# A five-engine kernel of cross attention, a selective scan and a quantized FFN: the steps between the last residual sum and the first scan of the second half in another order

### What does this kernel compute?

```python
# x: (8, 64, 256), ctx_768: (8, 1601, 192)
x = x + xattn(layernorm(x), ctx_768, Wq, Wk, Wv, Wo, bo)    # 16 heads of 64

def attn(x, norm_w, x_proj_w, dt_proj_w, dt_proj_b, A_log, D, out_proj_w):
    xn = x * rsqrt(mean(x * x) + 1e-6) * norm_w
    delta_lo, Bs, Cs = split(xn @ x_proj_w.T, [16, 80])
    dt = softplus(delta_lo @ dt_proj_w.T + dt_proj_b)
    A = -exp(A_log)                                          # (256, 64)
    h = exp(dt[..., None] * A) * h + dt[..., None] * b[:, None, :] * x[..., None]   # 64 tokens, one after the other
    y = einsum('mdn,mn->md', h, c)
    return (y + xn * D) @ out_proj_w.T

x = x + attn(layernorm(x), ...)
x = x + mx_fp6(layernorm(x)) @ mx_fp6(weight).T + bias       # blocks of 32, one scale each
```

### Which lines change?

On VectorE and ScalarE the two rows of the normalization are taken apart: row 1 first, row 0 in the skip term's steps (`skip` 0 and 1), which now stand behind dta and behind the low part of the dtx columns. The low part of B (`b_low`) stands behind the whole of row 1's Newton step; before, it stood ahead of that step's second half. On TensorE the turning of the FFN weight (`fw`) goes from between the turns of part 0 into the wait ahead of the last `project_v`, the turns 4 and 5 go behind `dtx_cols`, and there is less filler at four places. GpSimd takes `seed` 0 ahead of `dta` 1. The scratch of the normalization and the FFN weight exchange their PSUM banks (2 and 4). Cut to its core:

```diff
@@ -286,13 +286,13 @@
-    dt1, zabs1, rnew1 = ps_pair(misc, 0), ps_pair(misc, 1), ps_pair(bank[2], 0)
+    dt1, zabs1, rnew1 = ps_pair(misc, 0), ps_pair(misc, 1), ps_pair(bank[4], 0)
     xw1, xD1 = ps_pair(bank[0], 0), ps_pair(bank[3], 1)
-    ve1, step1 = (bank[2][:, P * k:P * k + 2 * NLAST].rearrange("p (h q) -> p h q", h=2) for k in (2, 3))
+    ve1, step1 = (bank[4][:, P * k:P * k + 2 * NLAST].rearrange("p (h q) -> p h q", h=2) for k in (2, 3))
     turn_ps = [[bank[2 * h][:, 0:P] if p == LAST else bank[1][:, P * h:P * h + P] for h in range(2)] for p in range(NP)]
...
     idle_ps = {b: bank[b][:, 3 * P:4 * P] for b in (0, 1, 2)}
-    fw_ps, c_ps, out_ps, var_ps, fT_ps = bank[4], bank[5], bank[3], bank[6], bank[1]
+    fw_ps, c_ps, out_ps, var_ps, fT_ps = bank[2], bank[5], bank[3], bank[6], bank[1]
     mean_bank = bank[4]
@@ -697,8 +697,8 @@
                 tail(LAST, "b_diag", i)
+            tail(LAST, "seed", 0)
             tail(LAST, "dta", 1)
-            tail(LAST, "seed", 0)
             tail(LAST, "b_diag", 2)
@@ -805,12 +805,17 @@
                         act.wait_ge(s_ms, p + 1)
-                        act.activation(rlog[:, 1, 0:n], ms_ps[p], ACT.Ln, bias=eps1_c[:], scale=1.0 + RMS_EPS).then_inc(s_rlog, 1)
-                        act.activation(rlog[:, 0, 0:n], ms_ps[p], ACT.Ln, bias=eps_c[:]).then_inc(s_rlog, 1)
-                        act.wait_ge(s_rlog, 2)
-                    else:
-                        act.wait_ge(s_var, p + 1)
-                        link(act.activation(rlog[:, :, 0:n], ve[:, :, 0:n], ACT.Ln))
+                        if i == 1:
+                            act.activation(rlog[:, 1, 0:n], ms_ps[p], ACT.Ln, bias=eps1_c[:], scale=1.0 + RMS_EPS).then_inc(s_rlog, 1)
+                            act.wait_ge(s_rlog, 1)
+                        else:
+                            act.wait_ge(s_var, p + 1)
+                            act.activation(rlog[:, 0, 0:n], ve[:, 0, 0:n], ACT.Ln).then_inc(s_rlog, 1)
+                            act.wait_ge(s_rlog, 2)
+                        act.activation(rguess[:, i, 0:n], rlog[:, i, 0:n], ACT.Exp, scale=-0.5).then_inc(s_rsq, 1)
+                        return
+                    act.wait_ge(s_var, p + 1)
+                    link(act.activation(rlog[:, :, 0:n], ve[:, :, 0:n], ACT.Ln))
                     act.activation(guess, rlog[:, :, 0:n], ACT.Exp, scale=-0.5).then_inc(s_rsq, 1)
@@ -949,17 +954,19 @@
                 copy_oT(t)
+                if t == TILES - 1:
+                    tail(LAST, "fw", 0)
                 copy_ao(t)
...
             tail(LAST, "xdt", 0)
+            tail(LAST, "rsqrt", 1)
+            tail(LAST, "scale", 0)
+            tail(LAST, "b_high", 0)
+            tail(LAST, "softplus", 0)
+            tail(LAST, "scale", 1)
+            tail(LAST, "seed_decay", 0)
             tail(LAST, "rsqrt", 0)
-            tail(LAST, "b_high", 0)
-            tail(LAST, "scale", 0)
-            tail(LAST, "scale", 1)
-            tail(LAST, "softplus", 0)
-            tail(LAST, "fw", 0)
-            tail(LAST, "seed_decay", 0)
             tail(LAST, "dtx_low", 0)
@@ -1093,10 +1100,10 @@
                         dve.wait_ge(s_dt[0], 1)
-                        dve.wait_ge(s_rlog, 2)
-                        dve.wait_ge(s_zp, p + 1)
+                        dve.wait_ge(s_rlog, 1)
                         mark(dve.tensor_scalar(ve1[:, 1], ms_ps[p], 1.0 + RMS_EPS, RMS_EPS * LN_EPS, ALU.mult, ALU.add))
-                        mark(dve.tensor_scalar(ve1[:, 0], ms_ps[p], LN_EPS, None, ALU.add))
+                        dve.tensor_scalar(ve[:, 0, 0:n], ms_ps[p], LN_EPS, None, ALU.add).then_inc(s_var, 1)
+                        return
                     dve.tensor_scalar(ve[:, 1, 0:n], ms_ps[p], 1.0 + RMS_EPS, RMS_EPS * LN_EPS, ALU.mult, ALU.add).then_inc(s_var1, 1)
@@ -1109,21 +1116,21 @@
-                    guess = rguess[:, :, 0:n]
+                    guess = rguess[:, 1, 0:n]
                     dve.wait_ge(s_rsq, p + 1)
                     sync()
-                    mark(dve.scalar_tensor_tensor(step1, guess, -0.5, ve1, ALU.mult, ALU.mult))
-                    mark(dve.tensor_tensor(z_ps[p], z_ps[p], spread(guess[:, 1], p), ALU.mult))
-                if name == "zabs":
-                    guess = rguess[:, :, 0:n]
+                    mark(dve.scalar_tensor_tensor(step1[:, 1], guess, -0.5, ve1[:, 1], ALU.mult, ALU.mult))
+                    dve.wait_ge(s_zp, p + 1)
+                    mark(dve.tensor_tensor(z_ps[p], z_ps[p], spread(guess, p), ALU.mult))
                     sync_but(1)
-                    mark(dve.tensor_tensor(rnew[:, :, 0:n], step1, guess, ALU.mult))
-                    mark(dve.tensor_tensor(rnew1, step1, guess, ALU.mult))
+                    mark(dve.tensor_tensor(rnew[:, 1, 0:n], step1[:, 1], guess, ALU.mult))
+                    mark(dve.tensor_tensor(rnew1[:, 1], step1[:, 1], guess, ALU.mult))
                     sync_but(1)
...
                     sync_but(1)
-                    mark(dve.scalar_tensor_tensor(rs[p][:], rnew1, 1.5, guess, ALU.add, ALU.mult))
+                    mark(dve.scalar_tensor_tensor(rs[p][:, 1], rnew1[:, 1], 1.5, guess, ALU.add, ALU.mult))
+                if name == "scaled":
                     sync_but(1)
@@ -1131,24 +1138,34 @@
                     dve.tensor_tensor(bc[p][STATE:P, :], bc_ps[p][STATE:P, :], rs[p][STATE:P, 1, :], ALU.mult).then_inc(s_bc, 1)
-                    dve.wait_ge(s_xwA, 4)
-                    mark(dve.tensor_tensor(xD1, xD1, spread(ve[:, 1, 0:n], p), ALU.mult))
-                    sync_but(1)
+                    sync()
                     mark(dve.tensor_tensor(xw1, xw1, spread(rs1, p), ALU.mult))
-                    sync_but(1)
-                    mark(dve.tensor_tensor(xD1, xD1, spread(rs1, p), ALU.mult))
                 if name == "skip":
+                    guess = rguess[:, 0, 0:n]
                     if i == 0:
+                        dve.wait_ge(s_xwA, 4)
                         sync()
+                        mark(dve.tensor_tensor(xD1, xD1, spread(ve[:, 1, 0:n], p), ALU.mult))
+                        dve.wait_ge(s_rsq, p + 2)
+                        mark(dve.scalar_tensor_tensor(step1[:, 0], guess, -0.5, ve1[:, 0], ALU.mult, ALU.mult))
+                        sync_but(1)
                         mark(dve.tensor_tensor(xD1, xD1, spread(rs1, p), ALU.mult))
                     else:
+                        sync_but(1)
+                        mark(dve.tensor_tensor(rnew1[:, 0], step1[:, 0], guess, ALU.mult))
+                        sync_but(1)
+                        mark(dve.tensor_tensor(xD1, xD1, spread(rs1, p), ALU.mult))
+                        sync_but(1)
+                        mark(dve.scalar_tensor_tensor(rs[p][:, 0], rnew1[:, 0], 1.5, guess, ALU.add, ALU.mult))
+                        sync()
                         dve.tensor_tensor(xD[p][:], xD1, spread(rs0, p), ALU.mult).then_inc(s_xD[p], 1)
...
                     mark(dve.scalar_tensor_tensor(dt1, z_ps[p], 0.0, sp[p][:], ALU.max, ALU.add))
-                    tail(p, "skip", 1)
-                    sync()
+                    mark(dve.tensor_scalar(ve[:, 1, 0:n], ms_ps[p], 1.0 + RMS_EPS, RMS_EPS * LN_EPS, ALU.mult, ALU.add))
+                    mark(dve.tensor_scalar(ve1[:, 0], ms_ps[p], LN_EPS, None, ALU.add))
+                    sync_but(2)
                     h, _, s = chunk(p, i)
@@ -1329,13 +1346,12 @@
             add_out(TILES - 1)
-            for name in ("project", "rs", "b_low", "zabs", "dt"):
+            for name in ("project", "rs", "b_low", "scaled", "dt", "dtx", "dta"):
                 tail(LAST, name, 0)
             tail(LAST, "skip", 0)
-            tail(LAST, "dtx", 0)
-            tail(LAST, "dta", 0)
             tail(LAST, "dtx_low", 0)
             tail(LAST, "dtx_low", 1)
+            tail(LAST, "skip", 1)
             tail(LAST, "scan", 0)
@@ -1574,7 +1590,6 @@
                         tail(LAST, "zdt", 0)
-                        stay_busy(1, alone=True)
                     pe.wait_ge(s_rc3, p + 1)
@@ -1587,6 +1602,8 @@
                         pe.wait_ge(s_bL, p + 1)
+                    else:
+                        pe.wait_ge(s_wdT, 1)
                     for h in range(2):
@@ -1594,7 +1611,7 @@
                     pe.wait_ge(s_fwq, QUANT_OPS)
-                    pe.wait_ge(s_last_oT, 1)
+                    pe.wait_ge(s_exp, NG * TILES)
                     for k in range(4):
@@ -1639,9 +1656,7 @@
                         pe.wait_ge(s_scan[0], NCH[0])
-                        if i == 2:
-                            pe.wait_ge(s_wdT, 1)
-                        if i == 4:
+                        if i in (2, 4):
                             pe.wait_ge(s_xD[p], 1)
@@ -1793,22 +1808,22 @@
             transpose_o(last)
-            stay_busy(3, alone=True)
+            tail(LAST, "fw", 0)
+            stay_busy(1, alone=True)
             project_v(last)
...
             project_out(last)
```

(7 more changed lines are left out.)

### What does the profiler show before the change?

How to read it: one execution, slowest core, us unless ns; L and a number is a source line. 1 busy time by engine, 2 the same in 40 slices (tenths; PEclk the granted TensorE clock), 3 DMA queues, 4 the chain that set the end, 5 groups by cost and what they waited for, 6 DMA issues and landing times.

```text
span 148.7 us, 3742 instructions; the slowest of 8 cores (146.7 to 148.7 us)
## 1 busy us (share of the span) xinstructions
PE 140.2 (94%) x1071; PEld 128.7 (87%) x1071; DVE 97.8 (66%) x236; ACT 72.3 (49%) x199; POOL 60.9 (41%) x91
## 2 busy tenths in 40 slices
PE   4989999999799999999999999999999999999971
PEld 4889998998599999999999999999887997889860
DVE  0314884869945935944946845775988487999670
ACT  3134526555164864463364346759711378881110
POOL 6068840004500030000002464999945769977000
PEclk9999999999999999999999999999999999999998
DMA  1999799400000000000000007100000004500000
GB/s 24 229 284 294 181 267 270 122 0 4 2 0 4 0 0 0 2 4 2 0 0 4 0 2 246 41 0 2 7 0 0 4 2 90 194 7 0 0 0 22
DMA packets 5985, 8.60 MB, mean 58 GB/s; under 512 B 1389, under 2 KB 3598, under 8 KB 5838
## 3 DMA queue, kind: packets, MB, share of 16 engines
q1 hardware_dynamic: 5886, 8.33, 20.0%
q10 hardware_dynamic: 80, 0.03, 0.1%
HBM read 8.28 MB, written 0.08 MB: 56 GB/s over the span
## 4 chain that ended last, share of the span: by engine, by line
PE 79%; DVE 9%; issue 4%; DMA 4%; ACT 1%; SPq 0%; DVEq 0%; ACTq 0%
PE bank L1500 13%; PE bank L1481 8%; PE bank L1502 6%; PE bank L1362 5%; PE bank L1460 4%; DMA bcr<-ctx 4%; PE bank L1552 4%; PE bank L1466 4%; PE bank L1463 4%; PE bank L1469 4%; PE bank L1470 4%; PE bank L1648 3%; PE bank L1442 3%; PE bank L1666 2%; PE bank L1534 2%
## 5 line engine op out<-in xcount | busy, mean ns | idle before, releaser
L1500 PE MATMUL bank<-rows,ptH 128*128 128x386 f32 (+1 forms) x104 | 34.0, 378 | 0.0
L758 ACT ACTIVATE ptH<-bank 128x384 fp32r<-128x384 f32 (+1 forms) x32 | 16.4, 518 | 24.9 <-PE bank L1481 24.8
L1502 PE MATMUL bank<-rows,ptL 128*128 128x194 f32 (+1 forms) x104 | 26.2, 252 | 0.0
L1030 DVE TENSOR_REDUCE cmax<-bank 128x1 f32<-128x384 f32 (+2 forms) x32 | 18.1, 567 | 11.2 <-PE bank L1470 11.1
L1041 DVE TENSOR_TENSOR ptL<-bank,ptH 128x384 fp32r<-128x384 f32 (+1 forms) x32 | 18.7, 587 | 9.2 <-ACT ptH L758 9.2
L1502 PEld LDWEIGHTS bank<-rows,ptL 128*128 128x128 f32 (+1 forms) x104 | 19.9, 191 | 0.0
L1500 PEld LDWEIGHTS bank<-rows,ptH 128*128 128x128 f32 (+1 forms) x104 | 19.6, 188 | 0.2
L750 ACT ACTIVATE prob<-bank,nmax 128x384 f32<-128x384 f32 (+2 forms) x32 | 17.2, 591 | 2.0 <-DVE nmax L1034 1.9
L1481 PE MATMUL bank<-ident,prob 128*128 128x128 f32 (+1 forms) x104 | 16.6, 276 | 0.9 <-DVE ptL L1041 0.9
L1481 PEld LDWEIGHTS bank<-ident,prob 128*128 128x128 f32 (+1 forms) x104 | 12.6, 141 | 3.1 <-issue 1.4
L1179 DVE TENSOR_TENSOR_SCAN state<-decay,bank 128x512 f32<-128x512 f32 x12 | 14.1, 1206 | 1.2 <-PE bank L1648 1.2
(11 more groups left out here) (275 smaller groups left out, 301.0 us busy)
## 6 DMA issues: line engine op xcount, KB each, us to landing
decay<-wq SPq DMA_DIRECT2D x4, 256.0 KB, 8.5
decay<-wk SPq DMA_DIRECT2D x4, 256.0 KB, 8.8
wo_s<-wo SPq DMA_DIRECT2D x1, 1024.0 KB, 10.9
bcr<-bc_scratch SPq DMA_DIRECT2D x2, 512.0 KB, 4.5
ct<-bc_scratch SPq DMA_DIRECT2D x4, 256.0 KB, 4.6
bcr<-ctx SPq DMA_DIRECT2D x2, 288.0 KB, 8.2
wv_a<-wv SPq DMA_DIRECT2D x1, 512.0 KB, 9.8
bcr<-ctx SPq DMA_DIRECT2D x1, 384.0 KB, 6.1
```

The costliest lines, as they stand in the source:

```text
L1030: ins = dve.tensor_reduce(cmax[:, t % 2, c:c + 1], bank[c][:, 0:n], AX.X, ALU.max)
L1500: pe.matmul(o_of(t)[:, 0:RW], ptH[i % PT_BUFS][0:m, k, :], rows[0:m, k0 + k, :], start=k0 + k == 0, stop=False)
L1502: last = pe.matmul(o_of(t)[:, 0:RH], ptL[i % PT_BUFS][0:m, k, :], rows[0:m, k0 + k, 0:RH], start=False, stop=k0 + k == KT - 1)
```

### How fast was the old version?

| what | before |
|---|---|
| median of 3 runs | 149.98 us (149.86 to 150.73) |
| the profiled execution's own time | 150.34 us |
| its span on the slowest core | 148.7 us (cores 146.7 to 148.7) |
| TensorE busy | 140.2 us (94%) |
| VectorE busy | 97.8 us (66%) |
| ScalarE busy | 72.3 us (49%) |
| GpSimd busy | 60.9 us (41%) |
| chain that ended last | PE 79%, DVE 9%, issue 4%, DMA 4%, ACT 1% |

### What did the forecast say?

The prediction took TensorE's order to bound the first scan and VectorE the rest: 121.8 + 0.2 + 1.9 gave first u at 124.0, with 0.6 and 0.1 the scan at 124.7, not 125.1; forecast 149.6 us, range 149.0 to 150.2.

### What happened to the run time?

The edit hardly moved the run time (-0.43%).

The changed kernel takes 149.44 us (median of 17 runs, 148.82 to 151.28); the kernel before, run beside it, 150.14 us (17 runs, 149.61 to 152.17). The ratio is 0.9957 with a 95% interval of 0.9938 to 0.9976: 0.4% faster, within the 1% band that the forecast called likeliest, and 0.16 us from the time forecast.

What follows compares the result with a forecast made beforehand.

Steps and rivals of the forecast that it cites:

- the 1% band: Whole kernel: a time within 1% of the kernel before, given 0.88; faster or slower by over 1%, 0.06 each.
- Dt earlier by 0.9 us: After the last residual sum: softplus input and dt come about 0.9 us earlier, at 121.1 instead of 122.00.
- the split of the normalization into its two rows: VectorE's first variance row no longer waits for the dt projection and skips the second logarithm: an estimated 0.4 us.
- moving the low part of B behind the Newton step: On VectorE, its wait for ScalarE until 119.68 no longer holds up the Newton step: another 0.5 us.
- The transposes of dtx at 121.8 instead of 122.97: On TensorE: with dtx starting near 121.3 instead of 122.47, its transposes start near 121.8 instead of 122.97.
- the x-D product that leaves the place between dt and dtx: On VectorE between dt and dtx: its removal brings dtx 0.2 us more.
- TensorE's turns decide the first scan: Before the first scan: turns behind the dtx transposes put it at 124.7; VectorE free near 124.3; gain 0.4 us.
- The FFN weight costs nothing on the path: In the wait for V: its transposes replace filler of about their length and cost nothing on the path.
- What the first scan gains reaches the end: From the first scan on: VectorE is bound by its scans and gates, so the 0.4 us should reach the end.
- the rival: TensorE idle 0.8 us before dtx transposes, clock falls to 1.2 GHz, end near 152.1 us; slower by over 1%: 0.06.

### Why was the prediction right, and where its steps were not?

**The main cause.** The kernel is 0.64 us faster by the ratio, 0.9957, and 0.70 by the medians, 150.14 to 149.44 us. The cause that the traces show is that VectorE and ScalarE reach dt 0.93 us earlier after the last residual sum, of which 0.45 us reach the first scan and 0.51 us the projection of y (its copy out of PSUM), on a core that isn't held up by the load of C. Two parts of the change carry it: with the low part of B back ahead of the Newton step's second half the first scan came 0.70 us later, and with the FFN weight back in the stretch 0.40. Averaged over all sixteen profiled cores of each kernel, waiting ones included, y's start moved from 22.34 to 21.88 us after the residual sum, 0.46 us. The part of the execution's time outside its cores' spans was 1.54 us in the mean of the changed kernel's timed runs, against 1.72 to 1.77 us in the kernel before on four other sets of runs. 0.46 and about 0.2 add up to the 0.64; that is an account and no proof, as the second term has no known cause. On another chip the same two kernels differed by 1.1% (0.9888, 0.9849 to 0.9928), and a kernel with the same steps on a third by 0.9% (0.9911). The gain of the stretch is the same there, and what is beyond it lies ahead of the residual sum, in waits for C of executions that were not profiled, or outside the spans, since from y's copy to the output's store are 7.67 to 7.69 us in every trace. It is not explained. That the time came out 0.16 us from the forecast is therefore in part luck: the forecast had a gain of 0.4 us in the stretch and nothing outside it.

**Dt earlier by 0.9 us: right, and the two halves nearly so.** The forecast gave 0.4 us to the split of the normalization into its two rows and 0.5 to moving the low part of B behind the Newton step. The product of z with the guess came 0.29 us earlier (2.79 to 2.50 us after the sum), and the Newton step's second half another 0.56 (3.54 to 2.69 in all, 0.85). With the low part of B put back ahead of the step, dt and the first scan came 0.70 us later, and the ratio was 0.9983 where a kernel with the changed kernel's steps had 0.9911 on the same chip. The split has no run of its own; its 0.29 us is read from the starts. The place is worth that only together with the rest: moved alone in the kernel before, it brought dt 0.30 and the scan 0.26 us.

**The transposes of dtx at 121.8 instead of 122.97: right within 0.2 us.** They start 5.58 us after the sum, which is 121.97 on the clock of the trace before. The forecast gave 0.2 us of this to the x-D product that leaves the place between dt and dtx; it brought 0.08 (dtx starts 0.39 us behind dt instead of 0.47), since dtx then waits 0.17 us for dt itself:

```profile
121.17 0.36 DVE L1178 TENSOR_TENSOR prob<-bank,dt_part 128x192 f32<-128x192 f32 x1 [0.17 <-DVE dt_part L1174]
```

**TensorE's turns decide the first scan: the step that failed.** The forecast had VectorE free 0.4 us ahead of TensorE (124.3 against 124.7). In the trace the first u (the scan's input, with the seed, the state that the first part left, added to it) is done 8.10 us after the sum and VectorE's last skip term at 8.26, so VectorE's skip terms decided, by 0.1 us. The forecast, which gave no working for the 124.3, had VectorE free 0.35 us too early: 8.26 is 124.65 on that clock. The last four skip terms start 0.11, 0.26 and 0.29 us apart, where the operations that do not wait for one before them start 0.10 to 0.14 us apart. TensorE was put 0.1 us too late, and that is the sum itself: 121.8 + 0.2 + 1.9 is 123.9, not 124.0, and the first u started at 123.89 on that clock. The size came out as it did because the two are nearly equal: with the turns moved the scan did not move at all, with the skip terms cut it moved by 0.09 us, with both by 0.54. The first scan was forecast 0.4 us earlier and came 0.45 earlier; that it came so close with the wrong engine named is luck. The Trainium skill's TensorE: Matmul & The Clock Gate, in its section on packing small matmuls, says that matmuls start and end in strict program order; by that rule a u can't pass turns that wait in front of it, and the trace agrees: the first u starts at 123.60, right behind the sixteen turns that start at 121.91, and with the skip terms cut, when its inputs from VectorE were there 0.6 us ahead, it still started behind the turns.

**The FFN weight costs nothing on the path: right, but its worth was missed.** In the wait for V it is free: from the last transposes of the attention output to the residual sum are 3.53 us in both traces. The forecast gave it no term of its own. Put back, with its copy on ScalarE behind softplus and the first variance row waiting for the dt projection again, it takes 0.40 us of the first scan's 0.45 and leaves dt nearly alone (0.11 us), since the copy of 0.60 us stands ahead of the second row's logarithm and the seed decay. That is shown by the trace. The timed ratio of that kernel, 0.9958, is not near the 1.000 that the trace calls for; the changed kernel was not timed on the same chip, so whether its time shows the loss stays open.

**What the first scan gains reaches the end: only in part.** The last scan came 0.60 us earlier, more than the first by 0.15, of which 0.13 is a shorter way from the first scan to the first gate (the product of the scanned chunk with C): 2.38 us in the kernel before and in the one with the low part of B moved alone, 2.24 to 2.25 in the changed kernel and the others built from it. Which part of the change does it was not tried. Against that, y also waits for TensorE, 10.04 us behind the matmuls of the second seed, which put yT 0.1 us later than VectorE alone would have; with the scans 0.54 us earlier still, y's copy did not move from 21.66. Ahead of that queue stands GpSimd, busy without a pause from 3.84 us after the sum, when the low part of B is there, to the end of the second seed at 11.48. The forecast took VectorE, busy for the whole of 128 to 131 us, for the only bound behind the first scan. And some cores wait for the load of C: six of the sixteen profiled cores of the changed kernel, with y's copy 0.4 to 0.7 us later on them, against three of sixteen before. The first gate asks 0.58 us earlier (11.10 to 10.52) and C's store starts 0.66 us earlier (5.06 to 4.40), so that the margin is the same, and six against three may be chance. With C's product 0.50 us earlier on VectorE one core of eight waited, which fits and shows no more. The forecast had no term for these waits, which only the second trace of the kernel before shows.

**The clock: the rival did not come.** TensorE was idle for 0.93 us ahead of the dtx transposes, where 0.8 was forecast, and busy for 2.07 of the 3 us from 119 to 122. The granted clock stayed at 1.00, the level of 2.4 GHz, there and behind it. The forecast's row for the clock covers 128 to 131 us and not this place; in the kernel before TensorE was busy for all of 119 to 122 us, so no row of before bore on a pause here. With the low part of B put back the pause was 1.64 us and TensorE busy for 1.36 us of the 3 from 120 to 123, and the clock stayed at 1.00 too.

### What carries over to other kernels?

When five engines meet in front of one step, price each engine's arrival there, not only that of the chain that ended last before: here dt came 0.93 us earlier, the scan 0.45, and taking away either of the next two bounds alone gave 0.09 us or nothing, both together 0.54, and even that did not reach the end, where GpSimd's and TensorE's queues were the next bound. An operation that waits for another engine, placed in the middle of the chain that decides, costs its wait and itself (0.70 us here), and so does a 0.60 us copy that only happens to stand in that queue; the same transposes in a place upstream that had held filler cost nothing. Which chip a ratio was taken on matters as well: kernels with the same steps gave 0.9957, 0.9911 and 0.9888 on three sets of runs, so an edit is compared with its base on the same chip. Starts counted from a common event, the same within 0.03 us on each undisturbed core, tell such changes apart where an interval of 0.4% can't.

### What did the runs show of the hardware that was not expected?

- The four loads of C, of 256 KB each, take a median of 3.8 to 6.8 us from issue to landing over the cores of the eleven traces, with the same issue order. In the two traces of the changed kernel the six cores that wait have 6.1 to 6.4 and the ten others 3.9 to 5.7; in other traces a core waits with 4.9. The longest wait at a first gate was 1.28 us, in the kernel with the turns moved and the skip terms cut. The store ahead of the loads, of 8 KB, took 1.7 us on every core but four of the kernel with C's product moved, where it took 1.9. The Trainium skill's DMA: Bandwidth & Descriptors, under latency and other measured facts, puts HBM's access latency at 0.2 us on average and 2 us at high load, a difference of 1.8 us against the 3.0 us of spread here; whether load on the HBM has a part in it was not tried.
- The time outside the cores' spans (execution's time less the longest span, mean of the timed runs) falls in two groups: 1.53 to 1.58 us in the seven sets of runs of kernels with 1059 matmuls on TensorE, 1.69 to 1.77 us in those of kernels with 1063 and 1071. The FFN weight's place divides them in the same way as the number of matmuls, and what makes the step was not tried.
- A pause of 0.93 us, with TensorE busy for 2.07 of the 3 us around it, left the granted clock at 1.00, and so did one of 1.64 us with TensorE busy for 1.36 of 3 us.
- On VectorE, operations of 128x32 and 128x64 that do not wait for one another start 0.10 to 0.14 us apart, though each takes 0.18 to 0.23 us; where one waits for a result of the last two before it, it starts 0.19 to 0.29 us behind.
